# Two row maxima ahead of a scan step at the beginning of the latent heads, and two normalisations moved to ScalarE

**Profile.** One profiled execution on the slowest core, in us unless ns is written; L12 is line 12 of the kernel. 1 busy time (PEld: TensorE's weight loads), 2 busy tenths in 40 slices (PEclk: granted clock), 3 DMA queues, 4 the chain that ended last, 5 costly groups with the idle time before them and its releaser, 6 DMA issues.

```text
span 647.8 us, 8135 instructions; the slowest of 8 cores (636.8 to 647.8 us)
## 1 busy us (share of the span) xinstructions
PE 584.7 (90%) x2619; PEld 437.3 (67%) x2619; DVE 476.1 (73%) x742; ACT 412.8 (64%) x738; POOL 395.9 (61%) x355
## 2 busy tenths in 40 slices
PE   2899888889999999988878999999999999999675
PEld 1587563378878888766766768787777778786332
DVE  3488658723869673887796988888898888894574
ACT  4578455869677746456677676858677676765334
POOL 0346564128757443166489999998879999664200
PEclk9999999988889889999899999999999999999969
DMA  8914653358875662645225444443424232226000
GB/s 244 274 48 93 157 139 118 82 144 288 243 260 166 195 210 78 130 72 82 70 50 57 94 73 111 73 110 73 98 51 95 54 68 61 58 72 229 0 1 32
DMA packets 34392, 73.74 MB, mean 114 GB/s; under 512 B 5840, under 2 KB 11920, under 8 KB 33712
## 3 DMA queue, kind: packets, MB, share of 16 engines
q1 hardware_dynamic: 34352, 73.24, 43.6%
HBM read 62.41 MB, written 4.92 MB: 104 GB/s over the span
## 4 chain that ended last, share of the span: by engine, by line
PE 47%; DVE 10%; POOL 9%; ACT 4%; DMA 4%; issue 3%; SPq 0%; DVEq 0%; POOLq 0%; ACTq 0%
PE pair_o L2358 7%; PE pair_o L2341 6%; PE pair_t L2444 3%; PE pair_g L108 2%; PE pair_g L110 2%; PE pair_g L109 2%; POOL scan_state L1809 2%; POOL scan_y L1825 2%; PE pair_s L108 2%; DMA wq_dram<-ternary_quant 2%; DVE scan_state L2111 2%; PE pair_s L110 2%; PE pair_s L2329 2%; PE pair_s L2328 2%; PE pair_s L109 2%
## 5 line engine op out<-in xcount | busy, mean ns | idle before, releaser
L2111 DVE TENSOR_TENSOR_SCAN scan_state<-scan_da,scan_state 128x512 f32<-128x512 f32 x64 | 105.2, 1644 | 17.6 <-POOL scan_state L1809 10.0
L1809 POOL TENSOR_TENSOR scan_state<-scan_u,scan_rows_b 128x512 f32<-128x512 f32 x64 | 92.9, 1452 | 0.0
L1825 POOL TENSOR_TENSOR scan_y<-scan_y,scan_state 128x256 f32<-128x256 f32 x64 | 72.0, 1126 | 5.0
L1823 POOL TENSOR_TENSOR scan_state<-scan_state,scan_rows_c 128x256 f32<-128x256 f32 x64 | 53.1, 829 | 32.6 <-DVE scan_state L2111 32.6
L2358 PE MATMUL pair_o<-pair_pt,pair_v 128*128 128x256 f32 x256 | 63.2, 391 | 0.5 <-DVE X L2106 0.5
L2025 ACT COPY pair_pt<-pair_t 128x512 f32<-128x512 f32 x64 | 37.2, 583 | 33.8 <-PE pair_t L2444 33.8
L2093 DVE TENSOR_REDUCE pair_nmax<-pair_s 128x1 f32<-128x512 f32 x64 | 43.4, 679 | 20.7 <-PE pair_s L2329 20.7
L2358 PEld LDWEIGHTS pair_o<-pair_pt,pair_v 128*128 128x128 f32 x256 | 48.5, 196 | 8.3 <-issue 1.9
L2341 PE MATMUL pair_o<-pair_wo,pair_ot 128*128 128x512 f32 x112 | 53.7, 603 | 0.0
L1905 ACT ACTIVATE pair_probs<-pair_s,pair_nmax 128x512 f32<-128x512 f32 x64 | 43.9, 686 | 10.8 <-DVE pair_nmax L2093 10.8
L114 POOL TENSOR_TENSOR pair_w<-base,pair_w 128x384 fp32r<-128x384 f32 (+1 forms) x32 | 44.5, 1394 | 7.5 <-DVE pair_qn L2171 7.5
(11 more groups left out here) (396 smaller groups left out, 1712.6 us busy)
## 6 DMA issues: line engine op xcount, KB each, us to landing
ternary_abs<-in_ffn_w SPq DMA_DIRECT2D x24, 352.0 KB, 5.4
ternary_raw<-in_ffn_w SPq DMA_DIRECT2D x24, 352.0 KB, 6.6
down_raw<-in_ffn_w SPq DMA_DIRECT2D x16, 512.0 KB, 6.1
base<-in_pair_w SPq DMA_DIRECT2D x8, 576.0 KB, 5.3
wq_dram<-ternary_quant SPq DMA_DIRECT2D x24, 176.0 KB, 3.8
base<-in_ffn_w SPq DMA_DIRECT2D x16, 256.0 KB, 3.8
scan_rows_b<-bc_dram SPq DMA_DIRECT2D x16, 256.0 KB, 6.0
pair_wo<-in_pair_w SPq DMA_DIRECT2D x8, 512.0 KB, 6.4
```

The source lines that it names most:

```text
L1809: pool.tensor_tensor(st[:, m % 3], g.u[:, ct], rows_b[:, n % NROW], ALU.mult).then_inc(s["dbu"], 1)
L1823: pool.tensor_tensor(own, own, rows_c[:, n % NROW], ALU.mult).then_inc(s["z"], 1)
L1825: pool.tensor_tensor(g.y[:, ct], g.y[:, ct], own, ALU.add).then_inc(s["y"], 1)
L2111: dve.tensor_tensor_scan(st[:, n % 3], da[:, n % 2], st[:, n % 3], 0.0, ALU.mult, ALU.add).then_inc(s["scan"], 1)
```

**Starting point.**

- time, median of 3 runs (lowest, highest): 653.75 us (652.36, 677.04)
- profiled execution: its time, span of its slowest core: 649.65 us, 647.8 us
- spans of the 8 cores: 636.8 to 647.8 us
- TensorE, VectorE, ScalarE, GpSimd busy: 90%, 73%, 64%, 61%
- granted TensorE clock, cores 0 to 3 / 4 to 7: 0.946 to 0.950 / 0.970 to 0.979

**Reference program.**

```python
def attention(q_full, k_full, v):                    # 16 heads, 512 keys
    scores = einsum('bhqd,bhkd->bhqk', q_full, k_full) / sqrt(DN + DR)
    attn = softmax(scores, axis=-1)                  # maximum, exp, sum, 1/sum
    return einsum('bhqk,bhkd->bhqd', attn, v)

def step(state, inp):                                # scan over 512 positions
    d, b, c, u = inp
    dA = exp(d[..., None] * A)
    state = state * dA + (d * u)[..., None] * b[:, None, :]
    y = einsum('bdn,bn->bd', state, c)
    return (state, y)
```

**Patch.** The first two maxima of the second head (tiles 4 and 5) move ahead of scan step 3, and scan steps 3 to 6 each move behind by a place; step 7 follows step 6 directly. ScalarE multiplies query tiles 2 and 3 of the first head by the reciprocal, where VectorE did. The exponential of tile 4 comes before the decay of step 5 on ScalarE. TensorE waits for the counts of two semaphores accordingly. All other slots are as before.

```diff
@@ on_scalar @@
         first_split(3)
+        norm(0, 0, 2)
         exp(3, 3)
         fill(FILLS[2])
...
                     act.copy(pt[:, :, q * P:(q + 1) * P], tb[q % 2][:].rearrange("p (k q) -> p k q", k=NP)).then_inc(s["pt_in"], 1)
-                    if u and more and q:
+                    if n == 0:
+                        norm(0, 0, 3)
+                    if more and q and (u or r + u == 0 and q == 1):
                         exp(n + NP - 1, q - 1)
                     if more and q:
                         decay(n + AHEAD)
-                    if u == 0 and q:
+                    if u == 0 and q and r + q > 1:
                         if q >= 2:
                             norm(r, 1, q - 2)
                         exp(n + NP - 1, q - 1)
@@ on_vector @@
         def normalise(n, u, q):
             dve.wait_ge(s["exp"], n + 1)
             dve.reciprocal(prec[:, q:q + 1], psum_[:, q:q + 1]).then_inc(s["prec"], 1)
-            if u == 0:
+            if u == 0 and n not in (2, 3):
                 dve.wait_ge(s["prec"], n + 1)
                 dve.tensor_scalar(pr_[:, q], pr_[:, q], prec[:, q:q + 1], None, ALU.mult).then_inc(norm_sem[0], 1)
...
         maximum(3, 3)
         normalise(2, 0, 2)
+        maximum(4, 0)
+        normalise(3, 0, 3)
+        maximum(5, 1)
         scan(3)
-        normalise(3, 0, 3)
...
-                    if more:
+                    if r + u == 0:
+                        if q > 1:
+                            maximum(n + NP, q)
+                            scan(n + AHEAD - 1)
+                        if q == NP - 1:
+                            scan(n + AHEAD)
+                    elif more:
                         if q:
                             maximum(n + NP, q)
                             scan(n + AHEAD)
...
                     if more and q:
                         normalise(n + NP - 1, (u + 1) % U, q - 1)
+                    if r + u == 0 and q == 1:
+                        scan(n + AHEAD - 1)
                     if more_pairs:
                         if at == (1 if r else 0):
                             rotate_a(r + 1)
@@ on_tensor @@
-                    pe.wait_ge(norm_sem[u], NP * r + q + 1)
+                    by_scalar = 2
+                    if r + u == 0 and q >= NP - by_scalar:
+                        pe.wait_ge(norm_sem[1], q + 1 - by_scalar)
+                    elif u:
+                        pe.wait_ge(norm_sem[1], NP * r + q + 1 + by_scalar)
+                    else:
+                        pe.wait_ge(norm_sem[0], NP * r + q + 1 - (by_scalar if r else 0))
```

**Predicted.** Around 324 to 350 us the bound was taken to be GpSimd's chain behind VectorE's fourth scan step, not TensorE. +2.8 us less about 0.3 won back gave +2.5 us: from about 653 us to 655.5 us, range 651 to 660.

**Effect.** About level: a run takes 0.41% more time than it did.

| | before | after |
|---|---|---|
| time, median (9 runs each, lowest) | 653.75 us (652.35) | 656.2 us (655.0) |
| ratio, 95% interval | | 1.0041 (1.0027 to 1.0054) |
| TensorE, start of score tile 2 to start of tile 8 | 24.79 to 24.82 us | 27.54 to 27.58 us |
| the same to tile 10 | 30.26 to 30.31 us | 33.01 to 34.29 us |
| the same to tile 11 | 33.95 to 33.98 us | 36.67 to 37.94 us |

The kernel became 0.41% slower, about 2.7 us; 655.5 us was forecast. The distances are ranges over the eight cores of the profiled execution. They start at the third score tile, which TensorE begins after a wait that the change doesn't touch, so they take out where on the clock of a core the stretch happens to lie. On core 2, the core whose rows of before are shown above, tile 2 starts at 317.87 us before and at 320.86 us after; 2.99 us must be taken off a time of after to lay it beside one of before.

A forecast was written before the change was run, and what follows sets the result against it.

The forecast's parts named there:

- the fourth scan step 2.8 us late: VectorE, behind two early maxima: the scan starts at about 328.0 us and not at 325.14, 2.8 us later.
- GpSimd's unbroken chain: GpSimd works without a gap from the fourth scan step's end, so its chain moves by as much, 2.8 us.
- about 0.3 us won back: ScalarE's fifth exponential, behind two normalisations of 0.72 us: its earlier maximum gives TensorE only some 0.3 us at 330.58.
- The low part of the query behind the scan: VectorE: the eighth scan step now stands ahead of the next query's low part, for which TensorE waits; no size given.
- the shift stays to the end: TensorE is busy 39.51 of 40 us from 360 us, so what is lost or won before 350 us stays.
- The strongest way to the other side: TensorE's idle stretches ahead of scores close and GpSimd's delayed chain speeds up where VectorE leaves it alone: 650.5 us.
- TensorE's two idle stretches: TensorE's idle times ahead of scores, 2.69 us (ahead of the seventh score tile) and 0.86 us.

**Why the forecast of a small loss was right.**

The forecast was 655.5 us, 2.5 us over a start of 653 us: the fourth scan step 2.8 us late, GpSimd's unbroken chain late by as much, about 0.3 us won back. Measured were 656.2 us against 653.75 us, a ratio of 1.0041 (1.0027 to 1.0054), about 2.7 us. The mechanism was right. That the sum came so close is in part luck: the delay was 0.3 us larger than its term, and the gain, though of about the size forecast, came from another place than the one named.

- **The main cause is the place of one instruction, VectorE's fourth scan step (step 3), behind the second early maximum.** Put back ahead of the two maxima, with steps 4 to 7 in their old slots and everything else of the change kept, the kernel had a ratio of 0.9995 (0.9978 to 1.0012) to the one before. With that one step late and steps 4 to 7 again in their old slots, cores with a granted clock of 0.93 to 0.95 took 652.8 us against 649.8 us before, and cores near 0.98 took 640.3 us against 638.3 us: a loss of 2.1 to 3.0 us. These two kernels differ in the place of one instruction, and in the eleventh score tile by 3.2 us (33.07 us against 29.83 us after the third).
- **That the scan step would be late: right, the size a little short.** Forecast 2.8 us, measured 3.1 us: the scan starts 10.40 us after the third score tile of the head, 7.27 us before. The sum took the sixth score tile at its old time, but it starts 8.3 us after the third and not 8.0, since its bank is freed by an exponential that now stands behind one of ScalarE's added multiplies of 0.72 us. The sum had given those multiplies a price only at the seventh tile.
- **That GpSimd's chain would carry it on: right.** GpSimd waited 10.6 us for the scan step where it had waited 7.5 us; the ninth scan step came 2.74 us late (29.91 us against 27.17 us after the third score tile), and the eleventh score tile 2.7 us or more (33.0 to 34.3 us against 30.3 us). How it reaches TensorE differs from the forecast in one point: in the changed kernel TensorE waits ahead of the ninth score tile, 4.24 us, and not ahead of the eleventh. About 0.4 us was regained on the way, inside GpSimd's own work: from the first multiply behind the late scan to the end of the product for the ninth step lie 18.1 us (332.55 to 350.66 us), and before 18.5 us (326.44 to 344.94 us).
- **That some 0.3 us would be won back, from the earlier exponential: wrong in its reason.** The early maxima were worth more at first: the seventh score tile started 0.95 us sooner (11.76 us against 12.71 us). But nothing of that lasts, because the eleventh score tile cannot start before the exponential of the ninth, and that stands behind the ninth scan step: it started 32.2 us after the third score tile on all eight cores, against 29.5 us before. The 0.4 us that were won back are those of GpSimd above. With the scan step back in its early place, 0.45 us stayed at the twelfth score tile.
- **The low part of the query behind the scan: seen, and not the cause.** In the changed kernel it makes the longest wait of TensorE in the stretch, 4.24 us. With the eighth scan step moved behind that low part the wait was gone and the ninth score tile started 4.5 us sooner (23.1 us against 27.6 us after the third), and yet the eleventh started at 33.0 us, now after a wait of 3.52 us; with the wait it had started at 33.0 us on the best cores. The longest wait of the page was not the one that set the end.
- **That the shift stays to the end: right in the main.** From 360 to 400 us TensorE was busy 38.85 of 40 us, nearly as before (39.51 us). From the start of the third score tile to a core's last instruction the profiled executions took 326.4 to 329.9 us before (median 327.5 us) and 328.6 to 330.2 us after (329.2 us), 1.7 us more by the medians, though the ranges overlap. The kernel with the scan step early took 325.5 to 327.2 us (326.1 us); the one that differs from it only in the late scan step took 328.9 to 330.0 us (329.2 us) on its six cores with a granted clock above 0.93 (the other two, near 0.89, took 348.7 and 349.3 us), so that of 3.2 us at the eleventh tile 3.1 us are left at the end.
- **The strongest way to the other side was that TensorE's two idle stretches close and GpSimd speeds up where VectorE leaves it alone.** The first idle stretch shrank from 2.69 to 1.06 us and the second grew from 0.86 to 1.64 us, so they did not close. GpSimd's gain is real but small, the 0.4 us above. GpSimd's product for the sixth scan step took 2.18 us before and 1.72 us after, with elementwise instructions of VectorE beside it both times (before, a scan too); the same product for the ninth step took 1.28 us before, while VectorE stood waiting. The Trainium skill, "SBUF — State Buffer", section "Who interferes with whom", says that a VectorE instruction with two inputs in SBUF contends with a GpSimd instruction that reads SBUF; 1.72 and 2.18 us beside such instructions, against 1.28 us without, agree with that.

**What to carry to other kernels.**

When an instruction on one engine releases a second engine that then works without a gap for some 18 us, its place in program order is worth more than any idle time that is closed on a third engine: here 3.1 us of delay at the head of GpSimd's chain against 0.95 us of TensorE's time won and not kept. Before moving something ahead of such an instruction, ask how long the moved instruction itself will wait, since it holds up all that stands behind it (the second maximum waited 1.32 us). And judge a wait by what remains when it is gone: the 4.24 us wait for the query's low part could be removed whole, and the eleventh score tile came no sooner than the 33.0 us that the best cores had with it.

**What the runs showed of the hardware that was not expected.**

An idle TensorE of some 4 us in this stretch was followed by a stretch at half clock. Busy times by stretch, the kernel after, core 2 (after the start, end and length: TensorE, its weight loads, VectorE, ScalarE, GpSimd, each with its count; the third number from the end is the granted clock):

```profile
344.20:348.40 4.20, 0.00 (x0) 0.00 (x0) 2.40 (x4) 0.65 (x1) 4.12 (x5) 0.75 0.42 28
348.40:353.00 4.60, 4.58 (x13) 3.70 (x14) 2.27 (x3) 3.46 (x7) 4.52 (x5) 0.50 0.20 59
353.00:358.00 5.00, 5.00 (x26) 4.09 (x25) 3.40 (x6) 3.75 (x8) 4.92 (x5) 0.99 0.00 0
```

The same stretch of the kernel before, core 2, where the waits ahead of tiles 8 and 10 were 1.32 us each:

```profile
342.00:348.00 6.00, 4.16 (x21) 3.25 (x21) 3.56 (x5) 4.67 (x9) 5.92 (x6) 1.00 0.95 89
348.00:353.00 5.00, 4.83 (x23) 3.88 (x23) 3.44 (x5) 4.23 (x10) 4.92 (x6) 1.00 0.05 19
```

The granted clock is 0.50 for 4.6 us after, 1.2 instead of 2.4 GHz, with 13 matmuls in them and 26 in the 5.0 us that follow. Before, TensorE needed 4.2 us of work from tile 8 to tile 10 (5.5 us less the wait of 1.32 us); after, it took 5.5 to 6.8 us without a wait. So on three cores the slower clock only filled the wait for GpSimd's chain, and on five it went beyond it: tile 11 starts 36.67 us after tile 2 on the best core and 37.94 us on the worst, a spread of 1.3 us where before it was 0.03 us. The Trainium skill, "TensorE: Matmul & The Clock Gate", section "What's actually happening", has TensorE at 1.2 GHz after it has been idle and at 2.4 GHz when busy, and the 0.50 behind 4.2 idle us agrees. The clock does not fall at once on every core: on core 4 it was still full in the idle stretch and in the first 1.1 us of work behind it.

```profile
347.60:351.70 4.10, 0.00 (x0) 0.00 (x0) 2.34 (x4) 0.59 (x1) 4.02 (x5) 1.00 0.78 53
351.70:352.80 1.10, 1.02 (x4) 0.86 (x5) 0.09 (x2) 1.10 (x3) 1.10 (x2) 1.00 0.35 31
353.10:356.20 3.10, 3.10 (x11) 2.55 (x10) 2.08 (x2) 2.01 (x5) 3.02 (x3) 0.50 0.48 100
```

In the kernel where the eighth scan step stands behind the query's low part, the idle time moved to tile 10, and the half clock with it (0.53 from 345.3 to 349.6 us):

```profile
345.30:349.60 4.30, 4.24 (x11) 3.36 (x11) 2.84 (x4) 2.96 (x7) 4.22 (x5) 0.53 0.00 0
```
